# Where the projections of a second attention layer are evacuated, and dummy transposes in a layer norm's wait

### What is the reference?

```python
x = layernorm(x + attention_0(x))   # 32 query heads of 128, 8 key heads, rotary, window 128
x = layernorm(x + ffn_0(x))         # silu(x1) * x2, hidden 512
# second layer: 32 heads of 16, causal, ALiBi
qkv = x @ w_attn + b_attn
scores = einsum('bqhd,bkhd->bhqk', q, k) * (1 / 16) + slopes * (pos_k - pos_q)
scores = where(pos_k <= pos_q, scores, -inf)
out = einsum('bhqk,bkhd->bqhd', softmax(scores), v).reshape(B, S, 512)
x = layernorm(x + out @ w_proj + b_proj)
x = layernorm(x + ffn_1(x))
```

### Which lines change?

All four query projections run before the loop over the quads; the third value projection comes behind them and the fourth goes into quad 0. The late keys go to quads 2 and 6, two at a time. VectorE masks all four units of a quad before it takes any evacuation, a first layer norm of the end is one block in quad 6, and the output projection, the transposes and the two halves of the feed-forward projection move one quad ahead (5, 7, 8 and 9). The low parts of the queries get a buffer of their own and are written with two instructions for each projection instead of four. Ahead of the transposes of the second 128 rows, 24 transposes of the identity go into an unused bank. GpSimd's list (splits of weights, rows of reciprocals) is reordered accordingly and is left out below.

```diff
--- before.py
+++ after.py
@@ -45,7 +45,7 @@
 LOAD_NO = {name: m for m, (name, _, _) in enumerate(LOADS)}
 EARLY = 2
 FIRST_FILL, LN_FILL, SCORES_FILL, SOFTMAX_FILL = 20, 24, 12, 12
-QUERY_FILL = 10
+QUERY_FILL, OWN_LN_FILL = 10, 24
 Q0_STAGE = ((0, 512), (1, 512), (0, 0), (1, 0))
 SLOT = {name: slot for name, slot, _ in LOADS}
 
@@ -75,7 +75,7 @@
             pass
 
         v1 = sb("v1", [P, TT, HID])
-        v1_rest = sb("v1_rest", [P, 2 * 2 * 7 * P - TT * HID])
+        q1_l = sb("q1_l", [P, CH, TT, P], f32r)
         ring = sb("ring", [P, 4, 512])
         aT_hl = sb("aT_hl", [P, 2, 4, SEQ], f32r)
         probs_all = sb("probs", [P, 2048])
@@ -127,7 +127,6 @@
 
         k1_h, k1_l = (b[:, :, :, :].rearrange("p l b k -> p (l b) k") for b in (k_hl, q_hl))
         q1_h = v_hl[:, :, :, :, :].rearrange("p l b t k -> p (l b) t k")
-        q1_l = aT_hl[:, :, :, OWN:SEQ].rearrange("p l c (t k) -> p l c t k", t=2)
 
         bank = [ctx.enter_context(nc.psum_tensor(f"bank{i}", [P, 512], f32)) for i in range(8)]
         A, S, T, O = bank[0:2], bank[2:4], bank[4:6], bank[6:8]
@@ -247,8 +246,8 @@
 
         FFNS = ((1, 0, (0, 1)), (2, 256, (2, 3)))
 
-        V_BANK = (bank[0], bank[1], T[0], T[1])
-        K_BANK, Q_BANK1 = ((bank[2], bank[3]), (T[0], T[0])), (O[0], O[1], T[0], T[0])
+        V_BANK = (bank[0], bank[1], T[0], T[0])
+        K_BANK, Q_BANK1 = ((bank[2], bank[3]), (T[0], T[0])), (O[0], O[1], T[0], T[1])
 
         PROJ_BANK, DOWN_BANK = (T[0], bank[0]), (bank[1], O[1])
         XT_BANK = (T[0][:, :],), (T[0][:, 0:256], T[1][:, 0:256])
...
@@ -919,8 +918,8 @@
             def l1_scores(n):
 
                 c, tiles = scored(n)
-                pe.wait_ge(s1_k, CH if n == 0 else c + 1 if n < CH else CH + c + 1)
-                pe.wait_ge(s1_q, 4 * c + 4)
+                pe.wait_ge(s1_k, CH if n < CH else CH + c // 2 * 2 + 2)
+                pe.wait_ge(s1_q, 2 * c + 2)
                 if n == 0:
                     pe.wait_ge(s1_v, 2)
 
@@ -930,7 +929,7 @@
                         for r in range(PAIRS):
                             rows = slice(r * PR, (r + 1) * PR)
                             last = nc.tensor.matmul(
-                                SC[r][:, cols], q1_l[rows, t // 2, c, t % 2] if term == 2 else q1_h[rows, c, t],
+                                SC[r][:, cols], q1_l[rows, c, t] if term == 2 else q1_h[rows, c, t],
                                 (k1_l if term == 1 else k1_h)[rows, c, 0:(t + 1) * P],
                                 start=term == 0, stop=term == 2)
                 last.then_inc(s1_s, 4)
@@ -1074,9 +1073,11 @@
             l1_keys(3, 0)
             l1_queries(0)
             l1_queries(1)
+            l1_queries(2)
+            l1_scores(0)
+            l1_queries(3)
+            pe.wait_ge(s1_qraw, 3)
             l1_values(2)
-            l1_scores(0)
-            l1_values(3)
             for n in range(QUADS):
                 if n + 1 < QUADS:
                     l1_scores(n + 1)
@@ -1086,45 +1087,45 @@
                 l1_transposes(4 * n)
                 if n == 0:
 
-                    pe.wait_ge(s1_v, 4)
+                    pe.wait_ge(s1_qraw, 4)
                 l1_transposes(4 * n + 1)
-                if n < 4 or n in (6, 8, 9, 10):
+                if n in (0, 2, 5, 6, 7, 8, 9):
 
                     if n > 0:
                         l1_pv(n - 1, 0)
                     pe.wait_ge(s1_pT[0], 2 * n + 1)
-                    if n < 2:
-                        l1_queries(n + 2)
-                    elif n < 4:
-                        l1_keys(2 * n - 4, 1)
-                        l1_keys(2 * n - 3, 1)
-                    elif n == 6:
+                    if n == 0:
+                        l1_values(3)
+                    elif n in (2, 6):
+                        l1_keys(n // 4 * 2, 1)
+                        l1_keys(n // 4 * 2 + 1, 1)
+                    elif n == 5:
                         l1_proj(0, range(CH))
-                    elif n == 8:
+                    elif n == 7:
                         own_transposes(0)
                     else:
-                        own_up(0, n - 9)
+                        own_up(0, n - 8)
                     if n > 0:
                         l1_pv(n - 1, 1)
                     l1_transposes(4 * n + 3)
                     if n < 4 or n % 2:
                         l1_recip_transposes(out_of(n))
-                    if n < 2:
-                        pe.wait_ge(s1_qraw, n + 3)
-                    elif n < 4:
-                        pe.wait_ge(s1_k, 2 * n + 2)
-                    elif n == 6:
+                    if n == 0:
+                        pe.wait_ge(s1_v, 4)
+                    elif n in (2, 6):
+                        pe.wait_ge(s1_k, 6 + n // 4 * 2)
+                    elif n == 5:
                         pe.wait_ge(s1_added, 1)
-                    elif n == 8:
+                    elif n == 7:
                         pe.wait_ge(s2_xT, 2)
                     else:
-                        pe.wait_ge(s2_add, n - 8)
+                        pe.wait_ge(s2_add, n - 7)
                     l1_transposes(4 * n + 2)
                 else:
                     l1_pv(n - 1)
                     l1_transposes(4 * n + 2)
                     l1_transposes(4 * n + 3)
-                    if n % 2:
+                    if n < 4 or n % 2:
                         l1_recip_transposes(out_of(n))
             own_gated_transposes(0, 0)
             own_gated_transposes(0, 1)
@@ -1133,6 +1134,7 @@
             own_down(0, range(2))
             l1_proj(1, (CH - 1,))
             own_down(0, range(2, HC))
+            fill(bank[2][:, 0:P], OWN_LN_FILL)
             own_transposes(1)
             own_up(1, 0)
             own_up(1, 1)
@@ -1313,7 +1315,7 @@
             def l1_q_high(c):
                 act.wait_ge(s1_qproj, c + 1)
 
-                after(act, s1_q, 4 * c - 4)
+                after(act, s1_q, 2 * c - 2)
                 nc.scalar.activation(q_raw[c % 2], Q_BANK1[c][:, 0:OWN], ACT.Identity,
                                      bias=battn_t[:, c:c + 1]).then_inc(s1_qraw, 1)
                 act.wait_ge(s1_qraw, c + 1)
@@ -1416,14 +1418,17 @@
             l1_k_high(3, 0)
             l1_q_high(0)
             l1_q_high(1)
-            for u in range(4):
+            l1_q_high(2)
+            l1_exp(0)
+            l1_q_high(3)
+            for u in range(1, 4):
                 l1_exp(u)
             for n in range(QUADS):
                 l1_pT(4 * n)
                 if n > 3:
                     l1_pT(4 * n + 1)
-                if n > 9:
-                    own_tanh(0, n - 10)
+                if n in (9, 10):
+                    own_tanh(0, n - 9)
                 if n + 1 < QUADS:
                     l1_exp(4 * n + 4)
                 if 0 < n < 5:
@@ -1432,20 +1437,18 @@
                     l1_recipT(out_of(n) - 1)
                 if n + 1 < QUADS:
                     l1_exp(4 * n + 5)
-                if n < 2:
-                    l1_q_high(n + 2)
-                elif n < 4:
-                    l1_k_high(2 * n - 4, 1)
-                    l1_k_high(2 * n - 3, 1)
-                if n == 8:
+                    l1_exp(4 * n + 6)
+                if n == 7:
                     own_xT_high(0)
                 if n + 1 < QUADS:
-                    l1_exp(4 * n + 6)
                     l1_exp(4 * n + 7)
-                if n in (6, 8, 9, 10):
+                if n in (2, 6):
+                    l1_k_high(n // 4 * 2, 1)
+                    l1_k_high(n // 4 * 2 + 1, 1)
+                if n in (6, 11):
+                    l1_pT(4 * n + 3)
+                if 4 < n < 10:
                     l1_pT(4 * n + 2)
-                elif n == 11:
-                    l1_pT(4 * n + 3)
             l1_recipT(OUTS - 1)
             own_gated_high(0, 0)
             own_gated_high(0, 1)
@@ -1745,11 +1748,9 @@
                 for e in range(2):
                     dve.wait_ge(s1_qh, 2 * c + e + 1)
                     own = slice(e * QT, (e + 1) * QT)
-                    for y in range(2):
-                        raw = q_raw[c % 2][:, y * P:(y + 1) * P].rearrange("p (t s) -> p t s", t=2)
-                        nc.vector.scalar_tensor_tensor(q1_l[:, y, c, :, own], raw, headscale_t[:, c, e:e + 1],
-                                                       word(q1_h[:, c, 2 * y:2 * y + 2, own]),
-                                                       ALU.mult, ALU.subtract).then_inc(s1_q, 1)
+                    nc.vector.scalar_tensor_tensor(q1_l[:, c, :, own], q_raw[c % 2].rearrange("p (t s) -> p t s", t=TT),
+                                                   headscale_t[:, c, e:e + 1], word(q1_h[:, c, :, own]),
+                                                   ALU.mult, ALU.subtract).then_inc(s1_q, 1)
 
             def l1_mask(u):
 
@@ -1892,11 +1893,12 @@
             l1_k_low(3, 0)
             l1_q_low(0)
             l1_q_low(1)
-            l1_values(2)
```

(68 more changed lines are left out.)

### What did one profiled run look like?

One profiled execution on the slowest core, in us unless ns is written; L12 is line 12 of the kernel. 1 busy time (PEld: TensorE's weight loads), 2 busy tenths in 40 slices (PEclk: granted clock), 3 DMA queues, 4 the chain that ended last, 5 costly groups with the idle time before them and its releaser, 6 DMA issues. The chain is left out here.

```text
span 533.4 us, 9648 instructions; the slowest of 8 cores (526.8 to 533.4 us)
## 1 busy us (share of the span) xinstructions
PE 497.8 (93%) x3284; PEld 425.7 (80%) x3284; DVE 419.7 (79%) x901; ACT 297.6 (56%) x811; POOL 336.3 (63%) x502
## 2 busy tenths in 40 slices
PE   7999899999999999999999999999999688878973
PEld 6988788888888888888888888889989576656751
DVE  3679989889888889889979978689787656766565
ACT  3477577567667656757666766503124665856400
POOL 0669989898989949928907907988658632611100
PEclk9999999999999999999999999999999889979979
DMA  8244131323222131131211211240313210100001
GB/s 178 74 152 172 47 112 63 98 98 100 76 72 92 59 100 59 42 99 44 77 41 40 80 41 39 80 140 5 134 56 121 83 41 1 41 2 1 1 0 39
DMA packets 13008, 37.34 MB, mean 70 GB/s; under 512 B 1824, under 2 KB 2080, under 8 KB 12832
## 3 DMA queue, kind: packets, MB, share of 16 engines
q1 hardware_dynamic: 12960, 36.73, 22.0%
HBM read 36.20 MB, written 0.52 MB: 69 GB/s over the span
## 5 line engine op out<-in xcount | busy, mean ns | idle before, releaser
L440 POOL TENSOR_TENSOR wo_l<-stage,wo_h 128x256 fp32r<-128x256 f32 x96 | 84.5, 880 | 7.7
L438 POOL CAST wq_h<-stage 128x256 fp32r<-128x256 f32 x92 | 48.1, 522 | 60.0 <-PE bank L575 47.9
L440 POOL TENSOR_TENSOR wq_l<-stage,wq_h 128x256 fp32r<-128x256 f32 x92 | 77.2, 840 | 7.4
L1147 ACT ACTIVATE work<-bank 64x512 f32<-64x512 f32 (+3 forms) x112 | 63.3, 569 | 28.8 <-PE bank L575 18.6
L573 PE MATMUL bank<-xT_h,wq_h 128*128 128x512 f32 (+1 forms) x200 | 73.2, 366 | 1.7 <-DVE work L1498 1.1
L575 PE MATMUL bank<-xT_h,wq_l 128*128 128x512 f32 (+1 forms) x200 | 71.5, 358 | 0.0
L574 PE MATMUL bank<-xT_l,wq_h 128*128 128x512 f32 (+1 forms) x200 | 71.4, 357 | 0.0
L573 PE MATMUL bank<-wo_h,aT_hl 128*128 128x512 f32 x152 | 60.9, 400 | 1.3 <-DVE aT_hl L1473 0.8
L574 PE MATMUL bank<-wo_l,aT_hl 128*128 128x512 f32 x152 | 59.4, 391 | 0.0
L575 PE MATMUL bank<-wo_h,aT_hl 128*128 128x512 f32 x152 | 59.4, 391 | 0.0
L438 POOL CAST wo_h<-stage 128x256 fp32r<-128x256 f32 x96 | 57.6, 600 | 0.0
(11 more groups left out here) (167 smaller groups left out, 1447.7 us busy)
## 6 DMA issues: line engine op xcount, KB each, us to landing
stage<-in_w_o SPq DMA_DIRECT2D x16, 512.0 KB, 3.7
stage<-in_w_q SPq DMA_DIRECT2D x14, 512.0 KB, 3.9
stage<-in_w_kv SPq DMA_DIRECT2D x16, 256.0 KB, 2.9
stage<-in_w_down SPq DMA_DIRECT2D x4, 512.0 KB, 3.6
probs<-in_xT SPq DMA_DIRECT2D x4, 256.0 KB, 6.5
stage<-in_w_q SPq DMA_DIRECT2D x4, 256.0 KB, 8.1
xn<-in_x SPq DMA_DIRECT2D x1, 1024.0 KB, 8.6
stage<-in_w_up0a SPq DMA_DIRECT2D x2, 512.0 KB, 3.8
```

The costliest lines, as they stand in the source:

```text
L438: nc.gpsimd.tensor_copy(w_h[key][:, piece], raw).then_inc(s_high, 1)
L440: last = nc.gpsimd.tensor_tensor(w_l[key][:, piece], raw, word(w_h[key][:, piece]), ALU.subtract)
L1147: return nc.scalar.activation(dst, src, ACT.Copy)
```

### What were the times without the change?

| what | value |
| --- | --- |
| time, median of 3 runs | 534.21 us (533.49 to 535.01) |
| the profiled execution, its own time | 535.83 us |
| its span on the slowest core | 533.4 us |
| TensorE busy (matmul) | 497.8 us, 93% |
| VectorE busy | 419.7 us, 79% |
| ScalarE busy | 297.6 us, 56% |
| GpSimd busy | 336.3 us, 63% |

### Faster or slower?

The edit saved 2.4% of the run time.

| | before | after |
| --- | --- | --- |
| time, median | 534.61 us (4 runs) | 521.55 us (4 runs, 521.30 to 522.29) |
| ratio, with 95% interval | | 0.9756 (0.973 to 0.9783) |
| the profiled execution, its own time | 535.83 us | 521.37 us |
| its span on the slowest core | 533.4 us | 519.6 us |
| TensorE busy (matmul) | 497.8 us | 491.9 us, 95% |

The kernel became 13.1 us faster, twice the forecast 6.5 us.

The account below looks back on a forecast made before the run. The prediction held TensorE short of released work in the second attention layer, through VectorE's order. From 534.2 us it took 4.5 us for the loop and 2.0 us for the end: 527.7 us, range 522.0 to 533.0 us.

Parts of the forecast that it names:

- The early quads win 7.0 us: Second attention layer's early quads: projecting queries before the loop and putting evacuations behind the four masks removes TensorE waits, 7.0 us.
- waits of 3.0 and 2.0 us: TensorE's wait before the scores of quad 2, 3.0 us, and the fourth query projection's wait one quad later, 2.0 us.
- keys and clock 2.0 us: The late keys' places in the early quads, together with the better TensorE clock, gain 2.0 us.
- The later quads lose 2.5 us: Layer norm in one piece in quad 6 holds TensorE back about 2 us; quad 10 without filler loses 0.5 us.
- The end wins 2.0 us: 24 dummy transposes in the last layer norm's wait speed the next projection's matmuls: about 2.2 us, 2.0 us let through.
- The costs that the prediction named: Layer norm ahead of two key evacuations in quad 6, about 2 us; quad 10 losing its filler, 0.5 us.

### Why was the prediction wrong?

The main cause of the 13.1 us is that the query projections left the loop over the quads of the second attention layer. Before, the queries of quads 2 and 3 were each projected, copied out and split into a high and a low part one quad ahead of their scores; TensorE waited for that chain and then ran in part at the lower level of its clock. The early part of the change alone, with everything later as before, cuts the time from the scores of quad 1 to the transposes of the second 128 rows from 93.81 to 86.78 us, by 7.0 us (means over the 8 cores, as all such durations here); the move of the later work then gives 83.48 us, and the end, from those transposes on, went from 21.80 to 19.92 us. A quad is four units of scores, which VectorE masks one after the other; quad n stands below for turn n of the loop, which begins with the scores of quad n+1.

- *The early quads win 7.0 us (waits of 3.0 and 2.0 us, keys and clock 2.0 us).* The sum was right: 7.0 us. The cause was named wrongly, so the right sum was in part luck. The prediction blamed the place of the evacuations among VectorE's masks. With only that place changed in the kernel before, on VectorE and ScalarE, the loop won 1.1 us and the time 0.5%; with the evacuations that remain in quads 0 and 2 (values, keys) put back between the masks in the kernel after, the time was not told apart. The scores of quad 2 need query 2 itself. The code says so in the wait ahead of the scores, and the releaser that the profile names, a mask, is only the last of the things waited for: on the slowest core VectorE waited 2.59 us for ScalarE before the query's low part, finished it at 424.04 us, and the scores began at 425.30 us, so earlier masks could save at most 1.26 us of the 2.96 us (an estimate from these rows).

  In the kernel after, the low parts are done six microseconds ahead of those scores, which wait for nothing. TensorE's idle time in quads 0 and 1 went from 6.43 to 1.66 us on one core; some 2.5 us more went with the clock (0.90 and 0.74 before, 1.00 after, for nearly the same work). The quads with the keys won nothing: quads 2 and 3 took 16.89 us with the early part alone, against 16.32 us before. No run moved the queries by themselves; the early part also shifts a value projection, halves the number of the low-part instructions and reorders GpSimd's list.
- *The later quads lose 2.5 us.* This is the step that failed, and it failed in sign: they won 3.3 us, and the loop so gained 10.3 us in place of 4.5 us. The costs that the prediction named did come: the wait behind the layer norm in quad 6 took 1.81 us on every core, and without its filler TensorE waited 0.44 and 1.02 us for copies in the last two turns, where it had waited 0.67 us (core 0). But the sum held only what the move costs and nothing of what it takes away: before, the layer norm stood in pieces among the masks of quad 7, TensorE was idle for 3.13 of 7.21 us there (core 0), 2.66 us of it ahead of the scores of quad 9, and ran at 0.77 in the quad behind. Putting the later work back brought that wait (2.71 us) and a clock of 0.78 back. With only the layer norm back among the masks the loop took 1.7 us more; the other 1.6 us were not split further. The profile before showed the loss, on its slowest core, in the stretches from 465 us on (busy times of the engines, then the granted clock):

```profile
465.00:475.00 10.00, 6.86 (x88) 4.93 (x90) 7.94 (x27) 5.32 (x15) 1.32 (x3) 0.89 0.01 3
475.00:485.00 10.00, 8.30 (x88) 5.28 (x80) 6.28 (x21) 5.76 (x15) 2.58 (x4) 0.77 0.00 0
```

- *The end wins 2.0 us.* It won 1.9 us; leaving the dummy transposes out lost 1.4 us of it, and the other 0.5 us has no cause shown. The prediction read TensorE's wait too long: from 506.4 to 511.04 us runs VectorE's part of the chain, while TensorE still had matmuls until 507.7 us and stood idle for 3.32 us, as its own row says:

```profile
511.04 1.11 PE L1003 MATMUL bank<-ident_t,xn 128*128 128x128 f32 x4 [3.32 <-DVE xn L1699]
```

- *Start of the layer.* The stretch up to the scores of quad 1 became 0.6 us shorter, which was not in the sum; it lies within what the cores differ by.

The forecast 6.5 us of gain (4.5 in the loop and 2.0 at the end) so became 7.0 + 3.3 + 1.9 + 0.6 us = 12.8 us in the mean span.

The Trainium skill, page "TensorE: Matmul & The Clock Gate", section "HAM oscillation — how this bites in real kernels", describes a loop whose waits drop TensorE to the lower clock again and again. The trace agrees for the kernel before (0.74 in quad 1 behind 4.54 us of idle time in quad 0, 0.77 in quad 8 behind 3.13 us in quad 7, on core 0; one core of the eight kept 1.00 in quad 8). What a higher clock in one quad is worth showed only over the whole loop: dummy transposes put into three waits of the kernel before raised the clock of quad 1 to 0.80 or 1.00 and shortened it by 1.6 us, but quad 9 fell to 0.67 on five cores and took 2.0 us more, and the loop kept its length (93.79 us).

### What carries over to other kernels?

Before blaming an order, list every wait of the instruction that starts late: the last releaser in the profile is one of them, and a value produced just one iteration ahead of its use can be the real limit. When work is moved, price the stretch it leaves as carefully as the stretch it enters; here the wait removed (2.7 us, and the clock behind it) was larger than the wait added (1.8 us). Judge a loop by durations between two marks on the same core, and see whether all cores show the difference in the same turn: the quad with the layer norm took 1.3 us more on average, and more on each core, with the layer norm back among its masks, which the time of the slowest of eight cores did not show.

### What did the hardware show unexpectedly?

Dummy transposes kept the clock up. After 24 transposes of 128 x 128 (2.78 us) in the layer norm's wait the next matmuls of 512 columns stepped by 0.23 us, at a granted clock of 1.00; without them they stepped by 0.43 us, at 0.50 (core 0). The Trainium skill, page "TensorE: Matmul & The Clock Gate", section "Part 4: PE-mode transpose", says that in one kernel the full clock did not engage for the transpose mode, which does not count as busy in the same way; here, with f32 transposes, the granted clock was at its full level behind them, so trace and page differ, and the measurement decides.

The granted clock differs between cores that run the same program. In the kernel after, core 4 ran quads 3 and 7 at 0.65 and 0.80, and took 4.85 and 7.57 us:

```profile
434.61:439.46 4.85, 4.85 (x51) 3.55 (x50) 4.14 (x14) 3.08 (x10) 1.32 (x3) 0.65 0.10 39
...
459.39:466.96 7.57, 6.13 (x59) 4.41 (x59) 3.56 (x11) 4.56 (x12) 6.57 (x12) 0.80 0.25 74
```

Core 0 ran both at 1.00 and took 3.91 and 6.22 us, though quad 2 ahead of them had taken both cores 8.6 us; its quad 3:

```profile
435.15:439.06 3.91, 3.65 (x51) 2.58 (x51) 3.77 (x14) 2.50 (x8) 1.33 (x3) 1.00 0.12 44
```

From the scores of quad 1 to the transposes of the second 128 rows it is 84.80 us on core 4 against 82.56 us on core 0, so a schedule's worth on one core holds within about 2 us only. What sets the difference was not tried.
